# The first stage of a Mamba and mixture-of-experts kernel: written out in full, with its work dealt differently among the engines

**Profiler page.** One profiled execution on the slowest core, in us unless ns is written; L12 is line 12 of the kernel. 1 busy time (PEld: TensorE's weight loads), 2 busy tenths in 40 slices (PEclk: granted clock), 3 DMA queues, 4 the chain that ended last, 5 costly groups with the idle time before them and its releaser, 6 DMA issues. The chain is left out here.

```text
span 2501.5 us, 33084 instructions
## 1 busy us (share of the span) xinstructions
PE 2358.2 (94%) x10524; PEld 1772.9 (71%) x10524; DVE 2420.6 (97%) x2092; ACT 1987.7 (79%) x3496; POOL 2203.1 (88%) x1258
## 2 busy tenths in 40 slices
PE   6737999999999999999999999999999999999996
PEld 3315777777777777777777777777777777777775
DVE  6779999999999999999999999999999999999995
ACT  7736888888888888888888888888888888888783
POOL 4415999999999999999999999999999999999996
PEclk9968999999999999999999999999999999999998
DMA  8962454454545344544544444454445444453433
GB/s 280 310 234 80 131 168 141 115 132 100 150 99 150 91 139 101 133 116 116 137 114 129 110 115 126 113 135 119 134 106 132 108 117 131 100 151 91 108 91 53
DMA packets 150681, 325.34 MB, mean 130 GB/s; under 512 B 16272, under 2 KB 116720, under 8 KB 133872
## 3 DMA queue, kind: packets, MB, share of 16 engines
q1 hardware_dynamic: 78640, 222.33, 26.1%
q0 software_dynamic: 70656, 100.70, 21.6%
q10 hardware_dynamic: 1216, 0.23, 0.0%
HBM read 250.84 MB, written 84.93 MB: 134 GB/s over the span
## 5 line engine op out<-in xcount | busy, mean ns | idle before, releaser
L494 POOL TENSOR_TENSOR ysum<-ysum,prod 128x1024 f32<-128x1024 f32 x480 | 1308.4, 2726 | 33.3 <-DVE prod L920 24.5
L911 DVE TENSOR_TENSOR_SCAN bank_x<-decay,bank_x 128x1024 f32<-128x1024 f32 x512 | 1200.8, 2345 | 0.0
L1117 PE MATMUL bank_l<-ext,w_sb 128*128 128x256 f32 x4096 | 968.9, 382 | 1.0 <-ACT og L689 0.6
L1136 PE MATMUL bank_l<-w_sb,hid 128*128 128x256 f32 x4096 | 957.2, 383 | 0.0
L1136 PEld LDWEIGHTS bank_l<-w_sb,hid 128*128 128x128 f32 x4096 | 762.6, 190 | 163.3 <-issue 67.7
L1117 PEld LDWEIGHTS bank_l<-ext,w_sb 128*128 128x128 f32 x4096 | 755.9, 190 | 135.5 <-issue 23.5
L639 ACT ACTIVATE hid<-bank_l,b_all 128x256 f32<-128x256 f32 x1024 | 430.9, 475 | 338.0 <-PE bank_l L1117 337.6
L920 DVE TENSOR_TENSOR prod<-bank_x,c_all 128x1024 f32<-128x1024 f32 x512 | 650.7, 1271 | 0.1
L854 DVE TENSOR_TENSOR bank_x<-du,bank_b 128x1024 f32<-128x1024 f32 x512 | 646.8, 1263 | 0.0
L630 ACT ACTIVATE decay<-delta,a_sb 128x511 f32<-128x511 f32 x1024 | 640.0, 707 | 1.2
L513 POOL DMA_INDIRECT out<-og,idx_all x256 | 409.3, 1599 | 49.5 <-POOL ysum L494 34.8
(11 more groups left out here) (97 smaller groups left out, 1612.0 us busy)
## 6 DMA issues: line engine op xcount, KB each, us to landing
c_all<-c_rows SPq DMA_DIRECT2D x128, 1024.0 KB, 5.3
w_sb<-in_w SPq DMA_DIRECT2D x32, 1024.0 KB, 7.7
decay<-in_x SPq DMA_DIRECT2D x32, 512.0 KB, 5.2
xn_rows<-decay POOLq DMA_DIRECT2D x32, 512.0 KB, 5.3
out<-yrow POOLq DMA_DIRECT2D x32, 512.0 KB, 7.1
xr<-xn_rows SPq DMA_DIRECT2D x30, 512.0 KB, 6.3
ex<-xn_rows,idx_all POOLq DMA_INDIRECT x256, 2.8
out<-og,idx_all POOLq DMA_INDIRECT x256, 4.9
```

The costliest lines, as they stand in the source:

```text
L494: nc.gpsimd.tensor_tensor(ysum[:, m % 2], first, prod[:, i], ALU.add).then_inc(sum_done, 1)
L911: nc.vector.tensor_tensor_scan(bank_x[:, s % 2], decay[:, k % 2, i].rearrange("p c t -> p (c t)"), bank_x[:, s % 2], 0.0, ALU.mult, ALU.ad ...
L1117: i = nc.tensor.matmul(bank_l[(q + k) % 2][:, (f % 2) * UT:(f % 2 + 1) * UT], w1_sb[:, e2, hc, f * P:(f + 1) * P], ext[:, k % 2, hc], star ...
L1136: i = nc.tensor.matmul(o, hid[:, (k - 1) % 2, f, c * K:(c + 1) * K], w2_sb[:, le2, f], start=False, stop=(f == FC - 1 and c == UB - 1))
```

**Old kernel.**

| what | value |
|---|---|
| time, median of 3 runs | 2505.29 us |
| the profiled execution, its own time | 2503.49 us |
| its span | 2501.5 us |
| mean granted TensorE clock | 0.983 |
| VectorE busy over the span | 2420.6 us (97%) |
| TensorE busy over the span | 2358.2 us (94%) |
| GpSimd busy over the span | 2203.1 us (88%) |
| ScalarE busy over the span | 1987.7 us (79%) |
| first and last statistics start | 5.0 and 123.5 us |
| last selection round ends | about 199.6 us |

**Computes.**

```python
def _attn(x, W_deltaBC, W_dt, b_dt, A_log, D_param):
    deltaBC = x @ W_deltaBC.T
    delta, Bmat, Cmat = jnp.split(deltaBC, [DT_RANK, DT_RANK + D_STATE], axis=-1)
    delta = jax.nn.softplus(delta @ W_dt.T + b_dt)
    A = -jnp.exp(A_log)
    deltaA = jnp.exp(delta[..., None] * A)
    BX = delta[..., None] * Bmat[:, :, None, :] * x[..., None]
    _, hs = jax.lax.associative_scan(_combine, (deltaA, BX), axis=1)
    return jnp.einsum('blds,bls->bld', hs, Cmat) + D_param * x

def _ffn(x, Wg, W1, b1, W2, b2):
    Sm = jnp.swapaxes(jax.nn.softmax(jnp.einsum('bsh,eh->bse', x, Wg), axis=-1), 1, 2)
    G, I = jax.lax.top_k(Sm, K)                       # K = 128 of 512 tokens per expert
    ex = jnp.take_along_axis(x[:, None, :, :], I[..., None], axis=2)
    h1 = jax.nn.gelu(jnp.einsum('bekh,ehf->bekf', ex, W1) + b1[None, :, None, :])
    out = G[..., None] * (jnp.einsum('bekf,efh->bekh', h1, W2) + b2[None, :, None, :])
    return jnp.zeros_like(x).at[jnp.arange(b)[:, None, None], I].add(out)

xn = _layernorm(x)                                    # x is 32 x 512 x 256, float32
return x + _attn(xn, ...) + _ffn(xn, ...)             # 16 states, 8 experts, F = 1024
```

**Modification.** The first stage is no longer a loop: all 32 batches are written out, and the semaphore increments that the loop's waits needed are gone. Of each batch's four chunks ScalarE normalises three and GpSimd the fourth. SyncE writes the normalised rows, between its loads, instead of GpSimd. The two transposed halves of a batch lie in two adjacent PSUM banks, and one ScalarE copy takes both instead of two. The first half's early selection rounds are 6 instead of 11, none of them ahead of the last batch's statistics; VectorE has 26 rounds behind instead of 21. The first batch's delta and du are made by GpSimd instead of VectorE. The copy of the first half's probabilities and its transposes come three batches later.

```diff
-EARLY = tuple(range(HALF + ROWS + 2, NB + 3)) + (NB + 4, NB + 6)
-LEAD = len(EARLY)
+EARLY = {NB: (0,), NB + 1: (1,), NB + 2: (2,), NB + 3: (3,), NB + 6: (4,), NB + 7: (5,)}
+LEAD = 6
...
         bank_x = ctx.enter_context(nc.psum_tensor("bank_x", [P, 2, HC * T], F32))
-        bank_l = [bank("bank_l0"), bank("bank_l1")]
-        tr_banks = bank_l + [bank_x[:, 0, 0:T], bank_x[:, 0, T:2 * T]]
+        bank_lw = ctx.enter_context(nc.psum_tensor("bank_l", [P, 2, T], F32))
+        bank_l = [bank_lw[:, 0, :], bank_lw[:, 1, :]]
+        tr_banks = [bank_lw[:, :, :], bank_x[:, 0].rearrange("p (c t) -> p c t", c=HC)]
         lg_banks = [bank_x[:, 1, 0:T], bank_x[:, 1, T:2 * T]]
...
         xn_done = sem("xn_done")
+        last_chunk = sem("last_chunk")
         xn_tr = sem("xn_tr")
...
-        turn = {name: sem(f"turn_{name}") for name in ("sp", "pool", "dve", "pe")}
-
-        def both(emit, count):
-
-            def run(eng):
-                emit(0)
-                with eng.Fori(1, count - 1) as i:
-                    emit(i)
-                emit(count - 1)
-                emit(count)
-            return run
-
         def batch_of(u, i):
...
                 wait(sp, sem, value)
-                if not isinstance(value, int):
-                    sp.sem_inc(turn["sp"], 1)
...
                     b = q * ROWS + r
-                    if isinstance(q, int) and b == HALF + ROWS:
+                    if b == HALF + ROWS:
                         load_w1(0, 0, 0)
                     if there(b, NB):
-                        held(xn_done, q * ROWS + r - 3)
+                        held(xn_done, b - 3)
+                        held(last_chunk, b - 3)
                         sp.dma_start(xin[:, r % 4], x_tiles[b]).then_inc(x_in[r % 4], 16)
-                    if isinstance(q, int) and b in (4, 5):
+                    if there(b - 3, NB):
+                        held(xn_done, b - 2)
+                        held(last_chunk, b - 2)
+                        sp.dma_start(xn_tiles[b - 3], xno[:, (r - 3) % 4]).then_inc(rows_out[(r - 3) % 4], 16)
+                    if b in (4, 5):
                         held(xnt_done, b * 2 - 6)
...
-            both(rows, NB // ROWS)(sp)
+            through(rows, NB // ROWS)
...
                         nc.gpsimd.tensor_tensor(rstd[:, r % 4], vare[:, r % 4], neg_half[:], ALU.pow).then_inc(rstd_done, 1)
-                    if there(b - 2, NB):
-                        pool.wait_ge(xn_done, b - 1)
-                        pool.dma_start(xn_tiles[b - 2], xno[:, (r - 2) % 4]).then_inc(rows_out[(r - 2) % 4], 16)
-
-            both(rows, NB // ROWS)(pool)
+                    if there(b - 1, NB):
+                        i4, c = (r - 1) % 4, TC - 1
+                        pool.wait_ge(shift_done, b)
+                        wait(pool, rows_out[i4], (b - 1) // 4 * 16)
+                        wait(pool, xn_tr, b - 4)
+                        pool.wait_ge(rstd_done, b)
+                        nc.gpsimd.tensor_scalar(xno[:, i4, c], xin[:, i4, c], rstd[:, i4, c:c + 1], shift[:, i4, c:c + 1],
+                                                ALU.mult, ALU.add).then_inc(last_chunk, 1)
+
+            through(rows, NB // ROWS)
             for r in range(4):
...
             take_lo(1)
+            take_delta(1, 0)
+            take_du(1, 0, 16)
             pool.wait_ge(picks_done, 2)
...
                     g, gq = q * 2 + r // GATE, r // GATE % 2
-                    if isinstance(q, int) and b == 5:
+                    if b == 5:
                         act.wait_ge(params_in, 16 * 7)
                         nc.scalar.activation(a_sb[:], a_sb[:], ACT.Exp).then_inc(a_exp, 1)
-                    if isinstance(q, int) and b == HALF + ROWS + 1:
+                    if b == HALF + ROWS + 4:
...
                         wait(act, xn_tr, b - 4)
-                        for c in range(TC):
+                        for c in range(TC - 1):
                             i = nc.scalar.activation(xno[:, i4, c], xin[:, i4, c], ACT.Identity,
...
-                        if isinstance(q, int) and b in (4, 5):
+                        if b in (4, 5):
                             act.wait_ge(xnt_in[par], 16)
                         wait(act, logits_done, b - 3)
-                        for hc in range(HC):
-                            nc.scalar.copy(xtr[:, par, hc], tr_banks[2 * par + hc][:, 0:T]).then_inc(xnt_done, 1)
+                        nc.scalar.copy(xtr[:, par], tr_banks[par]).then_inc(xnt_done, 2)
                     if r % GATE == 1 and there(g - 2, NB // GATE):
...
-            both(rows, NB // ROWS)(act)
+            through(rows, NB // ROWS)
...
                         wait(dve, xn_done, b - 4)
+                        wait(dve, last_chunk, b - 4)
                         nc.vector.scalar_tensor_tensor(out=shift[:, (r - 1) % 4], in0=mv[:, (r - 1) % 4, :, 0], scalar=-1.0,
...
                         dve.wait_ge(stats_done, b * TC + TC)
-                        dve.sem_inc(turn["dve"], 1)
                         for c in range(TC):
...
                         nc.vector.tensor_scalar(vare[:, i4], mv[:, i4, :, 1], EPS, None, ALU.add).then_inc(vare_done, 1)
-                    if isinstance(q, int) and b == 2:
+                    if b == 2:
                         parameters()
-                    if isinstance(q, int) and b in EARLY:
+                    for t in EARLY.get(b, ()):
                         dve.wait_ge(work_in, 1)
-                        top_round(0, EARLY.index(b))
-
-            both(rows, NB // ROWS)(dve)
-
-            def take_delta(nb, par):
-
-                dve.wait_ge(sp_step, nb * 2)
-                nc.vector.tensor_tensor(delta[:, par], delta[:, par], zabs[:], ALU.add).then_inc(delta_done, 1)
-
-            def take_du(nb, par, loaded):
-
-                dve.wait_ge(delta_done, nb)
-                dve.wait_ge(xnt_in[par], loaded)
-                nc.vector.tensor_tensor(du[:, par], delta[:, par], xnt[:, par], ALU.mult).then_inc(du_done, 1)
+                        top_round(0, t)
+
+            through(rows, NB // ROWS)
...
-            between = {9: lambda: take_delta(1, 0), 10: lambda: take_du(1, 0, 16)}
             dve.wait_ge(work_in, 2)
...
                     picks_numbered(0)
-                if t in between:
-                    between[t]()
                 top_round(1, t)
...
                     par = r % 2
-                    if isinstance(q, int) and b == HALF + ROWS:
+                    if b == HALF + ROWS + 3:
...
                         pe.wait_ge(xn_done, b + 1)
+                        pe.wait_ge(last_chunk, b + 1)
                         wait(pe, xnt_done, b * 2 - 2)
...
                             for c in range(TC):
-                                i = nc.tensor.transpose(tr_banks[2 * par + hc][:, c * P:(c + 1) * P],
+                                i = nc.tensor.transpose(tr_banks[par][:, hc, c * P:(c + 1) * P],
                                                         xno[:, r % 4, c, hc * P:(hc + 1) * P], ident[:])
...
                             wait(pe, lgt_done, q * 2 + (r - 1) // GATE - 1)
-                        if isinstance(q, int) and b == 1:
+                        if b == 1:
                             pe.wait_ge(wide_set, 1 + HC * GATE)
...
                         wait(pe, lsh_done, g - 1)
-                        pe.sem_inc(turn["pe"], 1)
                         for c in range(TC):
...
-            both(rows, NB // ROWS)(pe)
+            through(rows, NB // ROWS)
...
```

**Effect.** Run time stayed within half a per cent, down by 0.33%.

The new kernel takes 2494.89 us (median of 5 runs, 2493.0 to 2496.41) against 2504.37 us for the old one in the same runs: ratio 0.9967, interval 0.9956 to 0.9977, 9.5 us by the medians. The profiled executions differ by 8.0 us in span (2501.5 and 2493.5), and the whole of it stands ahead of the first scan, which comes 8.2 us earlier.

A forecast was written before the change was run, and what follows sets the result against it. VectorE's scan start sets the end; ahead of it, load round trips near the bandwidth, then selection rounds. Gains of 22 us, less 11 for five rounds, plus 2.4 returned, make about 14 us net: 2491 us, from 2480 to 2504.

The forecast's parts named there:

- Only the start of the scans counts: End of kernel: VectorE's scans run back to back from 201.4 us, so only moving their start pays.
- The hold of 8.1 us goes, and it is a late write among the residual copies: Ahead of the last batch: ScalarE's 8.1 us wait, read as a late rows write, vanishes with SyncE's own order.
- About 3.4 us per batch, and the last statistics near 110 us, 12.5 us earlier: Rows stage: 1.05 MB per batch at near 310 GB/s, last statistics near 110 us instead of 122.5.
- About 1.5 us of further slack: Ahead of the scans: about 1.5 us of ordinary slack goes along with the 8.1 us wait.
- Five more rounds cost 11 us, delta and du return 2.4: Behind the last probabilities: five added selection rounds give back 11 us; delta and du on GpSimd return 2.4.
- Rounds between the batches hold them up: Rows stage: six rounds between VectorE's last rows go, counted among what brings the last statistics 12.5 us earlier.
- Loads queuing behind writes as the way to slower: SyncE's queue: each load behind a 1.7 us write, at worst costing 45 us, about 2536 us; chance of slower 0.10.
- GpSimd's chunk off ScalarE's path: Normalisation: one chunk per batch, about 0.5 of 2.07 us, leaves ScalarE for GpSimd, behind its power, off ScalarE's path at best.

**Why the prediction had the sign and the main mechanism right, and the gain too large.**

Forecast were 14 us; measured are 9.5 by the medians (2504.37 to 2494.89 us, ratio 0.9967, interval 0.9956 to 0.9977) and 8.2 by the start of the first scan.

The main cause of the measured 9.5 us: in the old kernel ScalarE stood 8.1 us ahead of the last batch (the hold), because the write of batch 27's rows, whose buffer it needed, was issued at the same moment as four large residual copies and took up to 18.4 us to land, where the median was 5.3. With nothing changed but these copies held back until the rows had landed, the old kernel took 2497.03 us, 7.6 less than the 2504.60 beside it, ratio 0.9963, against 0.9967 for the whole change. The rest of the change cancels out in the trace: besides the hold, the last probabilities came 8.0 us earlier (6.0 of them already at the last statistics), and the stretch behind them grew by 7.9 us. For this rest the forecast had about 5 us net: 12.5 and 1.5 us gained, 11 paid for five more selection rounds, 2.4 returned. With the 8.1 us of the hold these terms come to 13.5, which it put down as about 14.

- **Only the start of the scans counts.** Right here: it came 8.2 us earlier and the span fell by 8.0. It is not exact for every kernel: behind the first scan the old and the new one took 2300.1 and 2300.3 us, but the old one with its copies held back took 2302.1 and the new one with the early rounds put back 2302.9. Why stays open.
- **The hold of 8.1 us goes, and it is a late write among the residual copies.** Right in size and cause. What removes it was put too narrowly, as SyncE's own order. With GpSimd writing the rows again in the new kernel the hold stayed away (2496.32 us); with the early rounds put back alone it stayed away too (2491.29 us); with both put back it returned, 9.08 us, and the kernel took 2502.08 us. Either part puts the write clear of the copies: it was issued 4.2 us ahead of them in the first of these kernels, 0.3 us ahead in the last, and there it was late again.
- **About 3.4 us per batch, and the last statistics near 110 us, 12.5 us earlier.** This is the step that failed, a term mis-sized: they came at 116.45 us, 6.0 earlier. As far as batch 24 the estimate held: its statistics came at 86.69 us, where 3.4 us a batch from 5.0 us on give 86.6. From batch 8 to batch 24 the pace was 3.53 us per batch (3.72 before), nearly the estimate, with the DMA engines busy for 97% of the time from 8 to 92 us. But the last seven batches took 4.25 us each, with the DMA engines only 53% busy from 100 to 120 us. They were held by order, not by bandwidth: ScalarE waited 3.3 us, ahead of batch 27, for transposes of probabilities that had long been ready; VectorE waited up to 6.0 us for matmuls that stood behind that; and these ran partly at half clock. With the transposes issued three batches earlier the last statistics came at 110.77 us and the time was 2490.63 us: the pace that was forecast, once this is mended, though 1.3 of the 5.7 us gained stood ahead of that wait, where the clock happened not to fall: there the estimate was met with some luck. The sum had taken the removal of six rounds from between the batches as the end of all waiting there.
- **About 1.5 us of further slack.** It was 1.9: beyond the hold, 0.6 us from last statistics to last normalisation and 1.3 us from there to the probabilities.
- **Five more rounds cost 11 us, delta and du return 2.4.** Right but for 0.7 us: the stretch behind the last probabilities grew by 7.9 us where 8.6 was forecast.
- **Rounds between the batches hold them up.** Only in part. Putting them back gave 9.9 us less behind and 7.3 us more ahead, 1.9 of which are scatter at batch 24; the first scan came 2.6 us earlier than in the new kernel.
- **Loads queuing behind writes as the way to slower.** It did not come: a load's median time to landing went from 5.2 to 5.4 us, and a write's fell from 5.3 to 4.0. The Trainium skill, "DMA: Bandwidth & Descriptors", section "Issuing engines are not separate DMA queues", says that transfers started by different engines end up on the same 16 DMA engines and interleave; by that rule moving the writes to SyncE's queue changes little. The times agree, 2496.32 us for writes by GpSimd and 2494.89 for writes by SyncE in the new kernel; the landings do differ, 6.4 us for a load and 6.4 for a write with the former, 5.4 and 4.0 with the latter, but the end does not hang on them.
- **GpSimd's chunk off ScalarE's path.** It freed ScalarE (2.08 to 1.58 us a batch) but mostly not the batch. The timeline of the new kernel at batch 24 (columns: start, duration, engine, line):

```profile
91.09 1.58 ACT L557 ACTIVATE decay<-decay,hid 128x256 f32<-128x256 f32 x3 [0.42 <-DVE hid L814]
```

```profile
91.63 1.01 POOL L417 TENSOR_TENSOR hid<-hid,neg_half 128x4 f32<-128x4 f32 x1 [1.28 <-DVE hid L828]
92.63 0.56 POOL L424 TENSOR_SCALAR decay<-decay,hid 128x256 f32<-128x256 f32 x1
```

GpSimd's chunk comes behind its power for the next batch, 1.01 us, and ends at 93.19 us; four chunks on ScalarE, 2.08 us from 91.09, would have ended at 93.17. In 26 of the 32 batches the two ends lie within 0.2 us of each other, so the round trip of a load is no shorter for it there. Where ScalarE came late, as at batches 27 to 29, the chunk was done before it. This part was not tried alone on the chip, and neither were the joint copy of the two halves and delta and du on GpSimd.

Writing the stage out, alone, took the old kernel to 2501.61 us (ratio 0.9988, interval 0.9979 to 0.9998), 3.0 us by the medians and 1.1 us by its first scan: real by the interval, and too small for the traces to say where it lies. How much of the 4.7 us by which batch 24 came earlier belongs to which part stays open, since batch 24 scatters by up to 1.9 us between traces of the same code.

**What to carry to other kernels.**

When an engine waits for a buffer to be written out, look at what else is issued in that microsecond: bulk copies that nobody needs yet should be held back until the last urgent write has landed, and one wait may do what a rewrite does. When work is taken from between the steps of a pipeline, do not count the pace at the bandwidth limit; look in the rows for the next wait of an in-order engine, and issue what it waits for as soon as its input is ready. Work moved behind the end of a stage is paid in full, while between the steps it is paid in part (here 9.9 us against at most 7.3).

**What the runs showed of the hardware.**

One 512 KB write landed in 18.4 us, in the trace where the median write took 5.3, when it was issued 0.1 us after the first of four DRAM to DRAM copies issued from another engine; 18.2 us in a second kernel, where it was issued 0.3 us ahead of the first copy. Issued 4.2 and 1.8 us ahead of it, in a third kernel, two such writes landed in 6.2 and 5.0 us, and the last three, issued 7 to 10 us behind it, in 12.1 to 12.2; where the copies came behind all the writes, the slowest took 8.1 and 6.8 us. The Trainium skill, "DMA: Bandwidth & Descriptors", section "Queues, rings and completion order", says that each DMA engine takes turns between the queues that have work for it, a packet at a time. The trace agrees so far that the write got through while the copies ran: it landed at 135.1 us, the last copy at about 137 us (the DMA engines moved 466 and 501 GB/s from 120 to 124 and from 124 to 128 us). No run here separates the taking of turns from the load on the memory.

TensorE's clock fell inside a stage in which it was busy most of the time. From 106.0 to 108.2 us it had almost no matmul (it waited 2.15 us); from 108 to 112 us the granted clock was 0.62 and then 0.53. From 84 to 118 us, where this happened twice, its 128x512 matmuls took up to 1063 ns where the median was 592. A short wait is not enough for it, though: in the old kernel TensorE waited 2.64 and 2.65 us, ahead of 95.14 and 101.29 us, and the granted clock was 1.00 from 95 to 97 and from 101 to 103 us. What decides between the two no run here shows; where the clock does fall, a short wait of one engine lengthens the work behind it.
